# Typed output projection, norms and logits in five groups, and expert results scattered to token order

**Profile.** The page is one execution under the profiler, slowest core; times in us unless marked ns, Lnnn a source line. Parts: engine busy times, 40 slices in busy tenths (PEclk is TensorE's granted clock), DMA queues, the critical chain, the costliest instruction groups (busy, mean ns, idle before and its releaser), DMA issues. The chain is left out here.

```text
span 3888.0 us, 61015 instructions
## 1 busy us (share of the span) xinstructions
PE 2549.7 (66%) x12452; PEld 1490.5 (38%) x12453; DVE 2106.8 (54%) x4558; ACT 1251.2 (32%) x4736; POOL 1767.5 (45%) x1877
## 2 busy tenths in 40 slices
PE   3984666644666666666665688868882635199990
PEld 2443444431222222222223533353331414199990
DVE  9664656643555555555555777767775355111113
ACT  0212333322233233333332376627661001033330
POOL 3016777774777777777776133303334220500005
PEclk6885555556787777777877699959996855599995
DMA  8246111105666666666665377616666413355543
GB/s 264 89 154 232 56 53 57 52 20 150 205 205 203 205 203 208 202 201 202 208 204 147 110 181 181 172 33 173 173 174 214 142 34 98 120 187 177 182 168 103
DMA packets 442105, 597.20 MB, mean 154 GB/s; under 512 B 105750, under 2 KB 374284, under 8 KB 441514
## 3 DMA queue, kind: packets, MB, share of 16 engines
q1 hardware_dynamic: 350840, 364.64, 30.4%
q0 software_dynamic: 78976, 220.62, 19.0%
q10 hardware_dynamic: 12228, 11.22, 0.9%
HBM read 413.61 MB, written 182.62 MB: 153 GB/s over the span
## 5 line engine op out<-in xcount | busy, mean ns | idle before, releaser
L1476 PE MATMUL ps_key<-xn,key_hot 128*128 128x260 f32 x1760 | 584.5, 432 | 86.3 <-DVE acc L1453 67.8
L1200 PE MATMUL ps_dst<-wide,node_hot 128*128 x880 | 606.6, 853 | 10.0 <-ACT xn L1141 9.9
L1012 POOL DMA_INDIRECT messages_to_src<-xn,slot_st x440 | 428.8, 975 | 232.9 <-issue 142.8
L1002 POOL DMA_INDIRECT kv<-node_rows,row_st x440 | 421.3, 958 | 145.5 <-issue 133.7
L752 POOL DMA_INDIRECT edge_records<-rec_st,place x416 | 404.4, 972 | 126.8 <-issue 126.8
L1453 DVE TENSOR_TENSOR acc<-acc,ps_key 128x260 f32 x880 | 374.3, 425 | 157.3 <-PE ps_key L1476 105.0
L1476 PEld LDWEIGHTS ps_key<-xn,key_hot 128*128 128x128 f32 x1760 | 265.6, 189 | 404.8 <-DVE acc L1453 295.2
L1200 PEld LDWEIGHTS ps_dst<-wide,node_hot 128*128 128x128 f32 x880 | 235.7, 282 | 378.0 <-issue 378.0
L1141 ACT COPY xn<-ps_dst 128x384 f32<-128x384 f32 x220 | 105.4, 479 | 773.2 <-DVE prod L1073 773.2
L1063 DVE TENSOR_TENSOR ps_dst<-ps_dst,emb 128x128 f32<-128x128 f32 x220 | 65.1, 296 | 500.1 <-PE ps_dst L1200 499.3
L1186 PE MATMUL ps_rt<-ident,rec_group 128*32 128x128 f32 x110 | 34.0, 310 | 431.8 <-ACT rec_group L1105 422.7
(11 more groups left out here) (374 smaller groups left out, 5099.3 us busy)
## 6 DMA issues: line engine op xcount, KB each, us to landing
w<-in_L_ffn_W SPq DMA_DIRECT2D x57, 1024.0 KB, 5.0
messages_to_dst<-kv SPq DMA_DIRECT2D x110, 512.0 KB, 4.0
xn<-messages_to_dst SPq DMA_DIRECT2D x110, 512.0 KB, 3.8
xn<-messages_to_src SPq DMA_DIRECT2D x110, 512.0 KB, 3.6
lo_row<-lo_rows SPq DMA_DIRECT2D x52, 512.0 KB
rel_row<-rel_rows SPq DMA_DIRECT2D x110, 128.0 KB, 4.4
kvq_by_type<-qkv SPq DMA_DIRECT2D x43, 252.0 KB, 2.0
w<-in_L_ffn_W SPq DMA_DIRECT2D x1, 8192.0 KB, 29.7
```

The source lines that it names most:

```text
L1002: pool.indirect_dma_start(kv[:, s, g, 0:ROW], None, kvq_dram[:, :], bass.IndirectOffsetOnAxis(ap=row_st[:, s, g:g + 1], axis=0)).then_inc( ...
L1012: pool.indirect_dma_start(to_src_dram[:, :], bass.IndirectOffsetOnAxis(ap=slot_st[:, s, g:g + 1], axis=0), msg[:, s, g, :], None).then_inc ...
L1200: last = pe.matmul(ps_dst[:, g, 0:ROW], node_hot[:, h, g, :], tab[:, ds(at[g], 1), :].rearrange("p o c -> p (o c)"), start=True, stop=True)
L1476: pe.matmul(ps_key[:, g, 0:d.MSG], key_hot[:, a.slot(2), g, :], ring[:, a.slot(4), g, :], start=True, stop=True).then_inc(summed, 1)
```

**Old kernel.**

| what | us |
|---|---|
| time, median of 3 runs | 3885.58 (3883.85 to 3887.17) |
| the profiled execution's own time | 3889.68 |
| its span in the profile | 3888.0 |
| busy in the span: TensorE matmuls / VectorE / ScalarE / GpSimd | 2549.7 / 2106.8 / 1251.2 / 1767.5 |
| granted TensorE clock, mean of the span | 0.758 of full speed |

**Computes.**

```python
x1 = layernorm(x)
agg = segment_sum(v * att, col) + segment_sum(v_i * att_i, row)   # [3125, 256], by node
o = typed_linear(concat([agg, agg], axis=1), Wa, ba, node_type)   # Wa: [19, 512, 256]
y = o + x1
yn = (y - mean(y)) / sqrt(var(y) + 1e-5)
x = x + yn * gamma[node_type] + beta[node_type]

xt = layernorm(x)                       # tokens of the expert layer
logits = xt @ Wr + br                   # [3125, 8]
top_p, top_idx = top_k(softmax(logits), 2)
weights = top_p / top_p.sum(-1)
xn = layernorm(xt)
h = gelu((xn * ln_g[e] + ln_b[e]) @ W1[e] + b1[e])   # 1024 hidden columns, for the two chosen experts
y = h @ W2[e] + b2[e]
out = x + sum over the two of weights * y
```

**Patch.**

- The normalized x is no longer saved in DRAM by node and read back. The projection reads it by type from the buffer that an earlier stage has already written (`nodes_by_type`), and adds it to the bias ahead of the matmul's result. The sums go by type into a buffer of their own, filled with zeros earlier.
- The weights Wa are loaded into buffers of their own without waits between the two halves; ScalarE copies the transposed tiles; SyncE stores the projected tiles, in place of GpSimd.
- gamma and beta rows are gathered by node type with 50 indirect DMAs, in place of the one-hot matmul.
- Gather, first norm, scale and shift, second norm and logits go in five groups of five blocks; the logits move from the expert block to this one.
- Each token sent to an expert carries four more columns: its row number and its second expert. The expert loop finds from them the row to which each result goes, and scatters results into token order by indirect DMA. At the end, plain DMAs read the two results per token in five parts, and the output is stored in five parts.

The diff, cut to its core:

```diff
+    typed_agg_dram = nc.dram_tensor("sums_by_type", (d.TT * P, D), F32).ap()
+    by_token_dram = nc.dram_tensor("expert_out_by_token", (1 + d.TOP * NPAD + d.XT * P, D), F32).ap()
...
+                act.dma_start(typed_agg_dram.rearrange("(t p) c -> p t c", p=P), zeros[:, 0:D].unsqueeze(1).broadcast_to([P, TT, D])).then_inc(zeros_out, 16)
+                act.dma_start(sorted_dram.rearrange("(t p) c -> p t c", p=P), zeros[:].unsqueeze(1).broadcast_to([P, d.XT, TW])).then_inc(zeros_out, 16)
...
             def _(pool):
+                pool.memset(res[:, d.FULL:NB, :], 0.0).then_inc(tail_zero, 1)
                 for b in range(NB):
                     pool.wait_ge(agg_ready, b // SL + 1)
-                    pool.indirect_dma_start(typed_x_dram[:, :], bass.IndirectOffsetOnAxis(ap=type_row[:, b:b + 1], axis=0),
+                    pool.indirect_dma_start(typed_agg_dram[:, :], bass.IndirectOffsetOnAxis(ap=type_row[:, b:b + 1], axis=0),
                                             agg[:, b, :], None).then_inc(a_sent, 16)
...
+                pool.wait_ge(wa_folded, 1)
+                for b in range(NB):
+                    for t, v in ((gain, gamma), (offset, beta)):
+                        pool.indirect_dma_start(t[:, b, :], None, v[:, :],
+                                                bass.IndirectOffsetOnAxis(ap=type_i[:, b:b + 1], axis=0)).then_inc(vec_in[b // SL], 16)
                 pool.wait_ge(y_stored[0], 16 * (TT - TT // 2))
                 pool.wait_ge(y_stored[1], 16 * (TT // 2))
-                pool.sem_inc(pool_turn, 1)
+                pool.wait_ge(a_sent, 16 * NB)
                 for b in range(NB):
                     pool.indirect_dma_start(agg[:, b, :], None, typed_out_dram[:, :],
-                                            bass.IndirectOffsetOnAxis(ap=type_row[:, b:b + 1], axis=0)).then_inc(a_back, 16)
+                                            bass.IndirectOffsetOnAxis(ap=type_row[:, b:b + 1], axis=0)).then_inc(a_back[b // SL], 16)
             @block.sync
             def _(sp):
                 for k in range(KD):
...
+                    sp.dma_start(wa[:, k], Wa[:, k * P:(k + 1) * P, :].rearrange("t p c -> p t c")).then_inc(wa_in[k], 16)
+                    sp.dma_start(wa_more[k], Wa[:, D + k * P:D + (k + 1) * P, :].rearrange("t p c -> p t c")).then_inc(wa_in[k], 16)
+                sp.dma_start(ba_all[:], ba.rearrange("(o t) c -> o t c", o=1).broadcast_to([P, T, D])).then_inc(ba_in, 16)
...
+                sp.dma_start(res[:, 0:d.FULL, :], x[0:d.FULL * P, :].rearrange("(b p) c -> p b c", p=P)).then_inc(x_back, 16)
+                sp.dma_start(res[0:d.TAIL, d.FULL, :], x[d.FULL * P:N, :]).then_inc(x_back, 16)
                 sp.wait_ge(a_sent, 16 * NB)
                 def load(a):
...
+                    s = a.slot(4)
+                    wait_done(sp, y_copied, a, 4)
+                    sp.dma_start(nodes[:, s, :], typed_agg_dram[ds(a.t * P, P), :]).then_inc(a_in[s], 16)
+                    sp.dma_start(xn_t[:, s, :], typed_x_dram[ds(a.t * P, P), :]).then_inc(a_in[s], 16)
+                def store(a):
+                    h = a.slot(2)
+                    sp.wait_ge(y_copied, a.t + 1)
+                    sp.dma_start(typed_out_dram[ds(a.t * P, P), :], y_out[:, h, :]).then_inc(y_stored[h], 16)
+                def step(a):
+                    store(a)
+                    if has(a, 4, TT):
+                        s = a.slot(4)
+                        sp.dma_start(nodes[:, s, :], typed_agg_dram[ds(a.t * P + 4 * P, P), :]).then_inc(a_in[s], 16)
+                        sp.dma_start(xn_t[:, s, :], typed_x_dram[ds(a.t * P + 4 * P, P), :]).then_inc(a_in[s], 16)
...
             @block.scalar
             def _(act):
-                act.wait_ge(a_var, 1)
-                act.activation(rstd[:], tmp_b[:], ACT.Sqrt).then_inc(a_std, 1)
+                def copy_x(a):
+                    h = a.slot(2)
+                    wait_done(act, a_turned, a)
+                    wait_done(act, y_ready, a, 2)
+                    act.copy(x_t[:, h].rearrange("p k c -> p (k c)"), ps_t[:, h, 0:D]).then_inc(at_ready, 1)
+                walk(act, TT, copy_x)
...
                 for k in range(KD):
-                    dve.wait_ge(wa_in, 32 * (k + 1))
-                    dve.tensor_tensor(wa_of[:, :, k, :], wa_of[:, :, k, :], wa_more, ALU.add).then_inc(wa_folded, 1)
+                    dve.wait_ge(wa_in[k], 32)
+                    dve.tensor_tensor(wa[:, k], wa[:, k], wa_more[k], ALU.add).then_inc(wa_folded, 1)
                 dve.wait_ge(ba_in, 16)
...
                 def add_bias(a):
                     ty = dve.value_load(tile_type_i[0:1, ds(a.t, 1)], min_val=0, max_val=T - 1)
-                    h = a.slot(2)
+                    h, s = a.slot(2), a.slot(4)
+                    dve.wait_ge(a_in[s], (a.turn(4) + 1) * 32)
+                    wait_slot(dve, y_stored[h], a, 2, 16)
+                    dve.tensor_tensor(y_out[:, h, :], xn_t[:, s, :], ba_all[:, ds(ty, 1), :].rearrange("p o c -> p (o c)"),
+                                      ALU.add).then_inc(with_bias, 1)
                     wait_done(dve, y_ready, a)
...
-                def hot(a):
-                    if a.c >= 2:
-                        wait_done(dve, v_ready, a, 2)
-                    dve.tensor_scalar(onehot_st[:, a.slot(2), :], types[:, ds(a.t * P, P)], lane_col[0:T, 0:1], None, ALU.is_equal).then_inc(v_hot, 1)
-                def node_rows(t, a):
-                    return t[:, ds(a.t, 1), :].rearrange("p b c -> p (b c)")
-                def scale(a):
-                    wait_done(dve, v_ready, a)
-                    dve.tensor_tensor(node_rows(agg, a), node_rows(agg, a), ps_v[:, a.slot(2), 0:D], ALU.mult).then_inc(v_scaled, 1)
-                def shift(a):
-                    wait_done(dve, v_scaled, a)
-                    dve.tensor_tensor(node_rows(agg, a), node_rows(agg, a), ps_v[:, a.slot(2), D:2 * D], ALU.add).then_inc(v_used, 1)
...
+                    wait_done(dve, with_bias, a)
+                    dve.tensor_tensor(y_out[:, h, :], y_out[:, h, :], ps_o[:, h, 0:D], ALU.add).then_inc(y_copied, 1)
+                walk(dve, TT, add_bias)
+                at = [slice(g * SL, g * SL + SL) for g in range(parts)]
+                def spread_of(source, cut):
+                    for b in range(cut.start, cut.stop):
+                        last = dve.bn_stats(stats[:, b, :], source[:, b, :])
+                    link(last)
+                    dve.tensor_tensor(mean[:, cut], stats[:, cut, 1], stats[:, cut, 4], ALU.add)
+                    dve.tensor_tensor(tmp_a[:, cut], stats[:, cut, 1], stats[:, cut, 4], ALU.subtract)
+                    link(dve.tensor_tensor(tmp_b[:, cut], stats[:, cut, 2], stats[:, cut, 5], ALU.add))
+                    dve.tensor_scalar(mean[:, cut], mean[:, cut], 0.5, None, ALU.mult)
+                    link(dve.tensor_tensor(tmp_a[:, cut], tmp_a[:, cut], tmp_a[:, cut], ALU.mult))
+                    link(dve.tensor_scalar(tmp_a[:, cut], tmp_a[:, cut], 0.25, LN_EPS, ALU.mult, ALU.add))
+                    dve.scalar_tensor_tensor(tmp_b[:, cut], tmp_b[:, cut], 1.0 / D, tmp_a[:, cut], ALU.mult, ALU.add).then_inc(a_var, 1)
+                def first_spread(g):
+                    dve.wait_ge(a_back[g], 16 * SL)
+                    spread_of(agg, at[g])
+                def finish_nodes(g):
+                    dve.wait_ge(a_std, 2 * g + 1)
+                    link(dve.reciprocal(rstd[:, at[g]], rstd[:, at[g]]))
+                    dve.wait_ge(vec_in[g], 16 * 2 * SL)
+                    if g == 0:
+                        dve.wait_ge(x_back, 32)
+                    blocks = range(g * SL, g * SL + SL)
+                    for b in blocks:
+                        last = dve.scalar_tensor_tensor(agg[:, b, :], agg[:, b, :], mean[:, b:b + 1], gain[:, b, :], ALU.subtract, ALU.mult)
+                    link(last)
+                    for b in blocks:
+                        last = dve.scalar_tensor_tensor(agg[:, b, :], agg[:, b, :], rstd[:, b:b + 1], offset[:, b, :], ALU.mult, ALU.add)
+                    link(last)
+                    for b in blocks:
+                        last = dve.tensor_tensor(res[:, b, :], res[:, b, :], agg[:, b, :], ALU.add)
+                    link(last)
+                    spread_of(res, at[g])
+                def second_norm(g):
+                    dve.wait_ge(a_std, 2 * g + 2)
+                    link(dve.reciprocal(rstd[:, at[g]], rstd[:, at[g]]))
+                    for b in range(g * SL, g * SL + SL):
+                        dve.tensor_scalar(xn[:, b, :], res[:, b, :], mean[:, b:b + 1], rstd[:, b:b + 1], ALU.subtract,
+                                          ALU.mult).then_inc(xf_ready, 1)
+                first_spread(0)
+                for g in range(parts):
+                    finish_nodes(g)
+                    if g + 1 < parts:
+                        first_spread(g + 1)
+                    second_norm(g)
```

(120 more changed lines are left out.)

213 lines of the change are left out of this document (69 added, 144 removed).

**Outcome.** Run time went down by 2.9%.

The changed kernel takes 3771.57 us (median of 4 runs, 3769.48 to 3772.96), the kernel before 3886.38 us beside it: a ratio of 0.9706, 95% interval [0.9694, 0.9718], 115 us less. The profiled execution took 3772.03 us, its span is 3770.2 us.

The account below looks back on a forecast made before the run. The prediction took the kernel, where changed, as bound by a row of stages that hardly overlap. From 3885.6 us, -67 (gathers to logits), -31 (end), +3 (projection) and +4 (routing, zero fill) gave 3794.6 us, say 3795, range 3778 to 3822.

Parts of the forecast that it names:

- VectorE's work in the pipeline: Gathers to logits: VectorE's 61 + 25 us, less some 7 us of routing, without one-hots but more small instructions: 80 us.
- wait for the first five gathers: After the last projected tile: VectorE begins after 5 gathers, 5 x 1.25 us and about 4 us to land, 10 us.
- TensorE's last logits: End of the five-group pipeline: TensorE's logits of the last group add about 8 us.
- -67: Last projected tile to the logits: 98 us in five groups replace 165 us of stages in a row, in us.
- the end, -31 us forecast: Kernel's last stretch: plain reads, 32 us of adds, 9 us before and 10 us behind, 51 us for 82.
- the typed projection, +3 us: Projected tiles: gathers, second loads and x share the DMA engines, shorter preparation gives some back: +3 us.
- The extra routing, +4 us: Token routing: extra routing fields and the zero fill together cost +4 us.
- The feared case: Expert loop: row finding and indirect store enter TensorE's chain, 1.8 us per 57 tiles, 103 us, 3898 us; no chance given.

**Why the direction was right and the size too small.**

**The main cause of the measured outcome.** Two stages that ran as rows of serial steps became pipelines of five parts with less work in them, and they give 77.9 and 44.6 us, more than the whole 117.8 us between the two profiled spans; the other stretches add up to +4.7 us. From the last projected tile to the logits 165.0 us became 87.1 us, and from the last matmul of the expert loop to the end 90.2 us became 45.6 us. With the five groups of the first stage put back into one, the kernel took 3810.36 us, 39 us more, and the stage 129.4 us: about 42 us of the 77.9 are overlap of gathers, VectorE and TensorE. The other 36 us were there without any groups. They come mainly from VectorE's shorter way from the last gather to the first block of the second norm: 82.8 us before (the first two rows) and 48.8 us with one group (the last two; start, duration, engine and line, instruction):

```profile
3143.25 6.83 DVE L1605 TENSOR_TENSOR acc<-acc,xn 128x6400 f32<-128x6400 f32 x1 [36.22 <-DMA acc<-typed_out,type_row]
3226.01 8.17 DVE L236 TENSOR_SCALAR xn<-res,mean,rstd 128x256 f32<-128x256 f32 x25
```

```profile
3136.46 8.28 DVE L1641 BATCH_NORM_STATS2 stats<-acc 128x6 f32<-128x256 f32 x25 [34.68 <-DMA acc<-typed_out,type_row]
3185.24 8.16 DVE L1677 TENSOR_SCALAR xn<-res,mean,rstd 128x256 f32<-128x256 f32 x25
```

Of the 34 us between the two, 22 us are three passes over all blocks that are gone (named below), and 8.0 us are VectorE's 21 waits for the one-hot matmuls, in the kernel before's view of waits:

```profile
DVE acc L1621 <- PE ps_v L1677: 8.0, 21, 2.0
```

With the old end put back the kernel took 3816.10 us, 44.5 us more; with the new end in one part 3793.54 us, 22.0 us more. So the end's gain is half plain reads in place of gathers, half overlap.

**The step that failed first: VectorE's work in the pipeline, taken as 80 us.** It measured 68.1 us, from 3113.46 us to the end of the last normalized block at 3181.54 us, as rows of the kernel after show:

```profile
3113.46 1.73 DVE L1639 BATCH_NORM_STATS2 stats<-acc 128x6 f32<-128x256 f32 x5 [9.75 <-DMA acc<-typed_out,type_row]
...
3179.83 1.71 DVE L1675 TENSOR_SCALAR xn<-res,mean,rstd 128x256 f32<-128x256 f32 x5
3190.84 0.37 DVE L1685 COPY logits<-ps_l 128x200 f32<-128x200 f32 x1 [9.31 <-PE ps_l L1723]
```

The prediction took the old busy time, 61 + 25 - 7 us, and let the savings and the additional small instructions cancel. In the traces they don't. The old stretch held an add of x over all blocks of 6.8 us, a first normalization of 8.2 us and 25 one-hots of about 0.27 us, together 22 us; the prediction named only the one-hots. All three are gone; the add of x is now part of the projected tiles, and the scale and shift absorb the normalization. The small instructions that were added cost less than their number suggests: a step over the five columns of a group starts 0.07 to 0.09 us after the one before where neither depends on the other:

```profile
3164.91 0.17 DVE L1641 TENSOR_TENSOR mean<-stats 128x5 f32<-128x5 f32 x1
3165.00 0.16 DVE L1642 TENSOR_TENSOR tmp_a<-stats 128x5 f32<-128x5 f32 x1
3165.07 0.16 DVE L1643 TENSOR_TENSOR tmp_b<-stats 128x5 f32<-128x5 f32 x1
```

These rows, too, are from the timeline of the kernel after. VectorE's busy time fell from 78.9 to 65.3 us. The two ends of the stage were sized well: 9.75 us of wait for the first five gathers, where 10 were forecast, and 9.3 us of wait for TensorE's last logits, where 8 were. The 10 us were in part luck: five issues and 4 us of landing were forecast, and the wait is 2.0 us until the first gather is issued, 5.0 us until the fifth is, and 2.8 us until its data is there. So -77.9 us in place of -67.

**The second step that failed: the end, -31 us forecast and -44.6 us measured.** 8 us of this are a plain slip: the old end was counted from 3806 us, where the next block begins, the new one from the last matmul, since its first 9 us hold the landing of the scatter. From there the old end is 90.2 us, not 82. The other 5 us are the new end itself, 45.6 us where 51 were forecast. The first add comes 16.3 us after the last matmul and not 9, because 9.3 us pass before the first read is issued. Against that the 50 adds take 23.0 us and not 32, since they follow each other at 0.46 us where they stood at 0.64 us before, and 6.3 us follow the last add, not 10. In the old code every add waited for the add before it, and most took their addresses from registers; in the new one addresses are fixed, and only a block's second add waits. The traces take the 0.18 us apart, the first blocks of the old loop being written out with fixed addresses (the kernel before on the timeline, then the kernel after in the chain that ended last):

```profile
3811.44 1.01 DVE L2013 SCALAR_TENSOR_TENSOR res<-got,gate,res 128x256 f32<-128x256 f32 x2 [4.85 <-DMA got<-expert_out,get_st]
```

```profile
3740.89 0.49 DVE res L2065
3741.39 0.02 issue
3741.41 0.89 DVE res L2065 x2
```

With an add of 0.48 us, the old pair with fixed addresses starts 0.53 us apart, and the pairs with register addresses 0.64 us: some 0.11 us for the addresses. In the new code a block's second add starts 0.52 us after its first, and the next block's first, which need not wait, 0.41 us later. So of the 0.18 us some 0.11 us are the addresses, and the rest is the wait that every other add no longer has.

**The step that was right only in its sum: the typed projection, +3 us.** It measured +2.1 us, but as -22.9 us before the first tile and +25.0 us over the 43 tiles; the prediction named both directions without sizing either. With the two halves of the weights loaded one after the other again, the first tile came 13.5 us later. With both at once the DMA engines move 354 GB/s on average up to the first tile, where they moved 244 before; the strips below, at 40 slices each, show that the rate while they move is about the same and that, but for one dip to 196 to 251 GB/s, the gaps are gone.

The kernel before, from the block's first vector instruction to the first tile (2949.6 to 3030.6 us), and the kernel after (2944.2 to 3002.3 us), GB/s by slice:

```profile
GB/s 76 347 351 348 349 364 369 380 387 71 129 65 0 16 239 359 387 390 374 394 368 388 368 18 0 0 138 318 375 351 348 464 423 417 263 39 31 25 25 24
```

```profile
GB/s 34 251 387 348 349 348 349 348 387 374 373 374 377 381 380 373 381 377 376 348 350 359 372 471 453 415 441 359 196 251 237 376 391 392 393 403 391 324 331 354
```

Before, the engines stand nearly still three times: while the first half of the weights is folded, while the second is, and over the last 10 us, at 24 to 39 GB/s. There TensorE waits for the load of the types for the one-hots (231.9 KB; these last 10 us moved 0.29 MB) and for its first tile, which was issued behind it in SyncE's queue, as the wait rows of the kernel before say:

```profile
PEld ps_ta L1653 <- DMA types<-in_node_type: 84.4, 1, 84.4
PE ps_ta L1653 <- DMA acc<-nodes_by_type: 84.0, 1, 84.0
```

The change has no such load any more, which fits the 9 us that are left of the 22.9 beside the 13.5; this part was read from the trace and not run by itself. The tiles then pay. With the 50 gathers of gamma and beta left out they took 88.6 us in place of 101.4, so the gathers cost 12.8 us. The Trainium skill, "DMA: Bandwidth & Descriptors", section "SWDGE vs HWDGE vs iDMA", says that GpSimd's queue and the queues of the sync and scalar engines feed the same 16 engines, which take turns among them; this run agrees, since GpSimd's gathers slowed tiles that only SyncE's queue feeds. TensorE's clock has a part in it that was not taken apart: the mean granted clock over the tiles was 0.97 before, 0.95 without the gathers, and 0.86 and then 0.96 with them, where TensorE waits 11.9 us for loads after the first tile (2.8 us without the gathers), and the same 258 matmuls took 59.3, 64.4 and 68.3 us. What costs the other 12 us is open. Candidates are two loads per tile, one queue for loads and stores, a load that now waits until the tile four before it is finished (before, only until that tile was transposed), a second add per tile on VectorE, and TensorE's 5 us of additional matmul time.

**The gathers were off VectorE's path and yet not free.** GpSimd's busy time is no measure of what they cost others: the bar of a gather is 0.95 us, and its data lands 2.9 to 5.6 us from issue while tiles run, median 4.1 us, where the gathers back with little else moving land in 2.7 us. The Trainium skill, "Perfetto Trace Analysis", section "DMA Instruction — SWDGE (GPSIMD)", says that the bar ends when the descriptors are written and not when the data has moved; the trace agrees.

**The extra routing, +4 us.** It measured +8.0 us: 2.8 us up to the first token send, 4.6 us over the 50 sends, 0.6 us behind them. The zero fill shows no cost of its own: the code before the block ends 5.4 us earlier than before in this profile, but between 2944.0 and 2950.6 us in the profiles of six kernels that all have the fill, against 2949.6 us without it. The sends became slower because VectorE now needs three instructions to stage a block where it needed two:

```profile
POOL tokens_by_expert L1806 <- DVE place_st L1861: 43.0, 12, 34.1
POOL tokens_by_expert L1806 <- issue: 11.8, 38, 0.4
```

This is the view of waits over the sends, of the kernel after (us in total, times, longest). One of the 12 waits, of 34.1 us, is the one for the first block; the other 11, together 8.9 us, are GpSimd waiting for VectorE within the loop, which it did not do before. That the third instruction, the copy of the four columns, is the cause was read from these waits and not tested by a run without it.

**The feared case did not come.** It was that finding rows and scattering would enter TensorE's chain with 1.8 us for each of 57 tiles. The loop takes 405.1 us in both traces, with TensorE busy for all of it, and 405.1 us as well with plain stores and no row finding put back. VectorE's busy time in the loop rose from 63.2 to 93.2 us, all of it hidden.

**What to carry to other kernels.**

Cut old and new at the same instruction before subtracting: a stage that is replaced ends where its last input is ready, and a barrier or a staging step counts for it. Where vector passes are merged, count the passes that vanish one by one from the trace rather than scaling the old busy time; here three passes of 22 us were gone. When a stage is rebuilt, size the preparation and the loop apart, since a faster start that loads everything at once can be eaten by the traffic that it overlaps with.

**What the runs showed of the hardware that was not expected.**

With reads in rows of 1 KB from SyncE's queue, and GpSimd's scatters beside them, the DMA engines moved 348 to 403 GB/s in 29 of the 40 slices up to the first tile; it was mainly gaps that made 244 GB/s of it in the kernel before. On VectorE, an add with its addresses in registers followed its forerunner 0.11 us later than one with fixed addresses. The 6.5 MB of expert results, read in one part, were there 21.3 us after the first issue, about 308 GB/s.
